# Turned row maxima go from SBUF into Q without a copy in DRAM, and lead the scores by less

### Which function is being tuned?

```python
def attention(q, k, v):                 # per batch and head: 16 heads of 8, T = 1024
    s = q @ k.T * 8 ** -0.5             # the first attention masks keys after the query
    return softmax(s) @ v               # softmax over the keys
x = x + attn_a(layernorm(x)); x = x + ffn(layernorm(x))
x = x + attn_b(layernorm(x)); x = x + ffn(layernorm(x))
```

### Which lines change?

The two shares `lead` become 0.30 and 0.20. The DRAM tensor and the store to it are gone; each of the three parts goes in two transfers (one for each half of the partitions) from 16 rows of `max_rows` into one row of Q, so a quad takes six transfers where it took a store and two loads. The semaphore's count follows.

```diff
-    lead = 0.38 if causal else 0.28
+    lead = 0.3 if causal else 0.2
...
-        rows_stored = sem("rows_stored")
+        NROWS = 16 * 2 * PARTS
...
-                        sp.dma_start(max_dram[q].rearrange("r q p -> (r q) p"),
-                                     max_rows[0:PARTS * QUAD * KB, q % 2, :]).then_inc(rows_stored, 16)
-                        sp.wait_ge(rows_stored, b * (16 * QUADS) + 16 * (r + step[1] + 1))
-                        for e in range(2):
-                            sp.dma_start(plane(Q[q], slice(MAX_ROW, MAX_ROW + PARTS), e, 1),
-                                         max_dram[q].rearrange("r (e k) p -> r e (k p)", e=2)[:, e]
-                                         ).then_inc(rows_loaded, 16)
+                        for part in range(PARTS):
+                            for e in range(2):
+                                at = (QUAD * part + PAIRS * e) * KB
+                                sp.dma_start(plane(Q[q], slice(MAX_ROW + part, MAX_ROW + part + 1), e, 1)
+                                             .rearrange("o (k p) -> o k p", p=P),
+                                             max_rows[at:at + PAIRS * KB, q % 2, :]).then_inc(rows_loaded, 16)
...
-                            pe.wait_ge(rows_loaded, b * (32 * QUADS) + 32 * (r + 1))
+                            pe.wait_ge(rows_loaded, NROWS * (b * QUADS + r + 1))
```

More of the change, by code:

```diff
@@ L864, in attend @@
 def attend(nc, outer, name, causal, X, next_norm, V, Q, K, qk_parts, stored, late_stores, loaded, w_out, bias_out,
-           ident, ident_bf, halves, mask, mask_row, x_dram, max_dram):
+           ident, ident_bf, halves, mask, mask_row, x_dram):
     with ExitStack() as ctx:
@@ L1302, in layer @@
     qk_b = [nc.dram_tensor(f"{n}_parts_b", (PARTS, BATCH * HEADS, C, HT), BF16, kind="Internal").ap() for n in "qk"]
-    max_dram = nc.dram_tensor("max_rows_dram", (QUADS, PARTS, QUAD * KB, P), BF16, kind="Internal").ap()
     x_dram = nc.dram_tensor("x_dram", (TOKENS, C), F32, kind="Internal").ap()
@@ L1450, in layer @@
         attend(nc, ctx, "aa", True, X, norms["fa"], V, Q, K, qk_a, stored_a, late_a, loaded_a, wproj[:, :], None,
-               ident[:, :], ident_bf[:, :], halves, mask_bf, mask_row, None, max_dram)
+               ident[:, :], ident_bf[:, :], halves, mask_bf, mask_row, None)
         feed_forward(nc, ctx, "fa", X, norms["fa"], norms["pb"], experts, ident[:, :], None)
@@ L1457, in layer @@
         attend(nc, ctx, "ab", False, X, norms["fb"], V, Q, K, qk_b, stored_b, late_b, loaded_b, wb[:, 3, :],
-               bo_sb[:, :], ident[:, :], ident_bf[:, :], halves, mask_bf, mask_row, x_dram, max_dram)
+               bo_sb[:, :], ident[:, :], ident_bf[:, :], halves, mask_bf, mask_row, x_dram)
         def store(sp, i, k, signal):
```

### What does the profiler show before the change?

The page is one execution under the profiler, slowest core; times in us unless marked ns, Lnnn a source line. Parts: engine busy times, 40 slices in busy tenths (PEclk is TensorE's granted clock), DMA queues, the critical chain, the costliest instruction groups (busy, mean ns, idle before and its releaser), DMA issues. The chain is left out here.

```text
span 1653.2 us, 33327 instructions
## 1 busy us (share of the span) xinstructions
PE 1523.0 (92%) x11648; PEld 640.3 (39%) x11648; DVE 1378.6 (83%) x3454; ACT 1130.9 (68%) x2232; POOL 248.0 (15%) x401
## 2 busy tenths in 40 slices
PE   5589999999999899972999999999999999998998
PEld 3323343343343367641123333333333333323766
DVE  6698988888988178882999999999999999933787
ACT  4407766767767677762068887888788877887775
POOL 5602222222212211152002000000000000001110
PEclk9759999999999999996589999999999999999999
DMA  5421111211110000046801111111111111000000
GB/s 155 147 70 31 39 53 33 60 32 56 37 48 14 2 2 1 0 65 116 161 1 32 31 31 31 31 31 31 31 31 31 31 31 31 2 3 1 14 19 20
DMA packets 100994, 65.56 MB, mean 40 GB/s; under 512 B 62744, under 2 KB 85656, under 8 KB 100848
## 3 DMA queue, kind: packets, MB, share of 16 engines
q1 hardware_dynamic: 100848, 63.66, 17.2%
HBM read 46.06 MB, written 17.56 MB: 38 GB/s over the span
## 5 line engine op out<-in xcount | busy, mean ns | idle before, releaser
L1146 DVE TENSOR_REDUCE ab_maxima<-ab_psA 128x1 f32<-128x512 f32 x1024 | 631.8, 683 | 7.5 <-PE ab_psA L1215 6.8
L1111 ACT ACTIVATE ab_weights<-ab_psB 128x512 f32<-128x512 f32 x1024 | 527.8, 604 | 131.7 <-PE ab_psB L1262 131.6
L1111 ACT ACTIVATE aa_weights<-aa_psB 128x512 f32<-128x512 f32 (+1 forms) x640 | 303.1, 562 | 126.8 <-PE aa_psB L1262 126.2
L1215 PE MATMUL ab_psA<-K,Q 64*128 64x512 bf16 x1024 | 271.2, 403 | 23.3 <-DVE ab_maxima L1120 20.5
L1262 PE MATMUL ab_psB<-Q,K 64*128 64x512 bf16 x2048 | 274.8, 377 | 0.6
L1284 PE MATMUL ab_psO<-ab_weights,ab_values 128*9 128x512 f32 x2048 | 267.8, 595 | 0.4 <-ACT ab_weights L1111 0.4
L1146 DVE TENSOR_REDUCE aa_maxima<-aa_psA 128x1 f32<-128x512 f32 (+2 forms) x384 | 222.9, 639 | 30.1 <-PE aa_psA L1215 29.7
L1215 PEld LDWEIGHTS ab_psA<-K,Q 64*128 64x128 bf16 x1024 | 77.4, 94 | 310.1 <-DVE ab_maxima L1146 260.8
L1215 PE MATMUL aa_psA<-K,Q 64*128 64x512 bf16 (+3 forms) x768 | 180.9, 344 | 8.2 <-DVE aa_maxima L1141 6.0
L1262 PE MATMUL aa_psB<-Q,K 64*128 64x512 bf16 (+3 forms) x1536 | 174.3, 325 | 0.2
L1284 PE MATMUL aa_psO<-aa_weights,aa_values 128*9 128x512 f32 (+3 forms) x1536 | 153.8, 487 | 15.1 <-ACT aa_weights L1111 12.0
(11 more groups left out here) (153 smaller groups left out, 1457.8 us busy)
## 6 DMA issues: line engine op xcount, KB each, us to landing
Q<-q_parts_b SPq DMA_DIRECT2D x288, 32.0 KB
K<-k_parts_b SPq DMA_DIRECT2D x288, 32.0 KB
Q<-q_parts_a SPq DMA_DIRECT2D x64, 96.0 KB
K<-k_parts_a SPq DMA_DIRECT2D x64, 96.0 KB
q_parts_a<-qk_split SPq DMA_DIRECT2D x24, 128.0 KB, 2.5
k_parts_a<-qk_split SPq DMA_DIRECT2D x24, 128.0 KB, 2.4
q_parts_b<-qk_split SPq DMA_DIRECT2D x24, 128.0 KB, 2.8
k_parts_b<-qk_split SPq DMA_DIRECT2D x24, 128.0 KB, 3.2
```

Of the source, the lines that this page charges most:

```text
L1111: act.activation(weights[:, weight_slot(b, r, unit), 0:n], psB[:, unit % SCORE_SLOTS, 0:n], ACT.Exp, scale=SCALE).then_inc(exp_done, 1)
L1146: dve.tensor_reduce(maxima[:, s].rearrange("p (j t) h -> p j t h", t=KB)[:, j:j + pairs, qt, half:half + 1], bank[:, 0:pairs * n].rearrang ...
L1215: mm = pe.matmul(bank[:, xx * n:(xx + 1) * n], span(Q[q], 0, e, x + xx, P * qt, P), span(K[q], 0, e, x + xx, CHUNK * half, n), start=xx == ...
```

### How fast was the old version?

| | |
|---|---|
| time, median of 3 | 1657.75 us |
| the profiled execution's own time | 1654.9 us |
| span of the profile | 1653.2 us |
| PE, DVE, ACT, POOL busy | 92%, 83%, 68%, 15% |
| causal attention, maxima `aa_maxima` on DVE (plain reductions) | 222.9 us in 384 |
| full attention, maxima `ab_maxima` on DVE | 631.8 us in 1024 |
| exponentials `ab_weights` on ACT | 527.8 us in 1024 |

### What was predicted before the run?

VectorE's stream was taken as the clock, so a shorter lead cuts what lies outside it. The full stage's -2.6 us and the causal stage's -1.3 us sum to -3.9 us: 1654.0 us, range 1650.5 to 1659.5.

### What happened to the run time?

The edit cost 1.1% of the run time.

The changed kernel takes 1676.49 us (median of four runs, 1674.47 to 1678.52) where the kernel before takes 1658.01 us beside it: a ratio of 1.0108, 95% interval 1.0086 to 1.0130, so 1.1% slower. The profiled execution took 1678.52 us with a span of 1676.8 us, 23.6 us more than the span before.

The account below looks back on a forecast made before the run.

Parts of the forecast that it names:

- six issues of about 0.29 us and one landing of 1.4 us: Causal handoff: replacing two landings, they make the chain some 0.3 us shorter, leaving 0.5 to 0.8 us of slack.
- The room: Causal handoff: 3.6 us between loads landing and scores starting, nearly all used by turning the maxima one group later, about 3.2 us.
- the causal stage was to gain 1.8 us by 3 units less of lead and give 0.5 us back: Causal attention: 0.08 of a quad off the lead, 0.5 us taken back because TensorE is nearly full: -1.3 us.
- the full stage's -2.6 us: Unmasked attention: 5 units out of the lead-in (-3.0 us), 1.28 more groups at the weave's pace (+0.4 us).
- The copy in DRAM lies on no critical path now: Handoffs before the change: causal loads land at about 341.0, the scores needing them start at 344.6, 3.6 us later.
- The adverse way that was named: Handoffs: transfers land 0.6 us late or turning waits; TensorE stalls 0.5 us in 30, 1669 us; over 0.2% slower given 0.17.
- Its other half, that the turning waits for GpSimd's split: Handoffs: the alternative cause of the same TensorE stall, about 0.5 us in each of 30, +15 - 4 us.

### Why was the prediction wrong?

The prediction said 1654.0 us, 3.9 us faster. The kernel became 18.5 us slower, 1676.49 us against 1658.01 us. The main cause is that the shorter lead and the slower route met: with the lead alone the kernel took 7.5 us more, with the transfers alone 1.5 us less (hardly to be told from nothing), and with both 18.5 us more. So on top of the shorter leads the six transfers cost 11.0 us (13.3 us set against the kernel with two of the six, which took 5.2 us more than before), though they cost nothing at the old leads. In the trace TensorE stands 15.6 us behind the rows of maxima that nothing waited for before. The second cause is the causal lead of 0.30 by itself, which lengthens that stage by 9.6 us in the trace.

- **The step that failed first: six issues of about 0.29 us and one landing of 1.4 us were to make the chain some 0.3 us shorter and leave 0.5 to 0.8 us of slack.** One issue takes 0.59 us (median of 192), six take 3.7 us one after the other, and the last lands 1.7 us after its issue. The figure of 0.29 us is what one transfer of the old route takes (0.31 us for the store, 0.55 us for two loads), and those are other forms of transfer. The room was nearly as predicted (6.9 us less 3.2 us for one group, 3.7 us): with only two of the six transfers the scores start 4.03 us after the first issue and nothing waits; with all six they start 4.88 us after it, 0.85 us later.
- **What that cost was not the idle time alone.** Against the trace with the short leads and the old route, the causal stage is 10.7 us longer (500.9 against 490.2 us) and the full one 7.0 us (729.0 against 722.0 us), and TensorE's marked idle time behind the rows is 10.7 and 4.9 us. That 10.7 us stands on both sides in the causal stage is chance. An ordinary causal quad became only 0.3 us longer for 0.57 us of idle time. Two causal quads became 2.6 and 2.5 us longer and the end of the stage after its last maxima 2.4 us, and in each of these three TensorE waited 1.25 us or more and its granted clock then fell to 0.50, the lower of its two levels (1.2 GHz), for some 3.5 us. How much of these is the slower clock and how much the longer wait was not separated. With the old route, with the old leads and with two of the six transfers no such fall stands in the trace after the causal stage's lead-in. These traces are one execution each; their 17.7 us is more than the 11.0 us of the medians, and how often the clock fell in the other executions is not known.
- **The step that failed second: the causal stage was to gain 1.8 us by 3 units less of lead and give 0.5 us back.** This took the weave's pace as fixed, as it is in the full stage. With the leads alone shortened the first weighted values of the causal stage do come 1.2 us earlier (37.2 instead of 38.4 us after its start), but a quad then takes 28.97 instead of 28.25 us on average, 10.8 us over 15 quads. With a causal lead of 0.34 it takes 28.31 us and with 0.46 28.28 us, so it is not the amount of lead. Why 0.30 places the units badly, and 0.34 does not, stays open.
- **What held: the full stage's -2.6 us.** VectorE paces that stage (busy for 659 of its 725 us), and cutting 5 units from the lead-in took it from 724.6 to 722.0 us wherever the rows were in time (with the old route, and with two of the six transfers). With the full stage's lead shortened alone it was 722.7 us, and the whole kernel 0.9997 of before (0.9988 to 1.0007): a gain that a stage of the trace shows and the total does not.
- **"The copy in DRAM lies on no critical path now" held too.** Taking it out at the old leads moved the time to 0.9989 (0.9978 to 1.0000) of before. There was next to nothing to win there.
- **The adverse way that was named had the right mechanism, and its size was partly luck.** It said that the six transfers land late and TensorE stalls 0.5 us in each of 30 handoffs, +15 us and 1669 us in all. The trace has 15.6 us of such idle time, but in 19 handoffs of 0.8 us on average, and by the medians the rows cost 11.0 us; the lead's own loss was not in it. Its other half, that the turning waits for GpSimd's split, did not happen (0.3 us in all). It was weighed too low, since the slack that it had to overcome was worked out with the unmeasured price of the issue.

The Trainium skill, page "DMA: Bandwidth & Descriptors", section "Anatomy of one DMA", says of a transfer issued by GpSimd that its fixed cost is "dominated by completion latency, not setup latency". For one of these transfers, issued by SyncE, the trace agrees: 0.59 us of issue against 1.7 us to its landing. It is six issues one after the other, 3.7 us, that outweigh the one landing behind them.

### What carries over to other kernels?

When a chain of transfers is replaced by more and smaller ones, count the issues one after the other, each at the price of its own form. A price from another form is no bound: here it was half. A gain in latency and a cut in the lead that hides it should be tried apart, since a route that is harmless with 6.9 us of room cost 11.0 us with 4.0 us of it. Look at the granted clock behind each long wait too, since a stage's mean hides it: here a quad with a wait of 1.25 us and a fall of the clock became 2.6 us longer. And where an in-order weave of uneven units is moved along, its pace has to be measured again: the causal quad went from 28.3 to 29.0 us on average by one such shift, while the quad of the full stage, whose units are all alike, kept its 42.7 us.

### What did the runs show of the hardware that was not expected?

A transfer from 16 rows of 256 bytes in SBUF into one row of SBUF holds the issuing queue for 0.59 us (median; 0.50 at least, 1.41 at most) and lands 1.7 us after its issue. In the kernel before, the store of 96 such rows to DRAM held it for 0.31 us and the load of three rows of 4 KB 0.26 us. So the price rises neither with the bytes (4 KB against 24 and 12 KB) nor with the number of 256-byte rows (16 against 96). What sets it was not tried.

Behind three waits of TensorE for rows, of 1.25, 1.40 and 1.98 us, the granted clock fell from 1.00 to 0.50 and came back some 3.5 us later; eight matmuls that take 1.04 us took 1.59 us behind the first of them. Behind the causal handoffs with waits of 0.6 to 0.8 us it stayed at 1.00, and so it did behind waits of up to 1.5 us in the full stage.

The same page of the Trainium skill, section "Rules for kernel authors", says that an access pattern on SBUF which steps partitions in any but its leading dimension goes astray, and that such blocking is to be done by separate transfers or on the DRAM side; no run here shows that.
